# The even gate-weight loads convert on the way, in GpSimd's DMA queue

### Which function is being tuned?

```python
xn = layernorm(x)                                    # x: (8, 2048, 2048)
# FFN weight, from two sets of 4 planes of 2048 x 2048
soft = sigmoid(pweight) - sigmoid(nweight)
weight = einsum('oin,n->oi', soft, exps * sigmoid(mask_weight)) * scale[0]
g = silu(einsum('bsi,oi->bso', xn, weight) + bias)
# attention: q, k, v = silu(xn @ w_qkv.T); scan over blocks of 256 tokens -> out
out = norm_w * (out * rsqrt(mean(out * out, -1) + 1e-6))
gate = sigmoid(einsum('bnf,of->bno', xn, w_gate))    # 16 heads of 128 columns
s = einsum('bno,fo->bnf', gate * out, w_out)
return x + s * g
```

### What does the change do?

For even heads the load goes straight into the bf16 buffer wg_sb, converting on the way, and is issued by GpSimd; there is no cast on VectorE. Odd heads keep the load into the f32 buffer and the cast, and that load now waits for the cast two heads back (the former one that used the buffer).

```diff
         def emit_wg_load(h):
             b = h % 2
-            tok_wgl[h] = sch.op("Q", (lambda h: lambda e: e.dma_start(
-                out=wg_f32[:].rearrange("p (c j) -> p c j", j=HD),
-                in_=wgateT_ap[h].rearrange("(c p) j -> p c j", p=128)))(h),
-                waits=[tok_wg.get(h - 1),
-                       tok_xn if h < 2 else None], inc=True, sem="wgf")
-            tok_wg[h] = sch.op("V", (lambda h, b: lambda e: e.tensor_copy(
-                out=wg_sb[b][:], in_=wg_f32[:]))(h, b),
-                waits=[tok_wgl[h], tok_gmm.get((h - 2, NTG - 1)),
-                       tok_xn if h < 2 else None], inc=True)
+            if h % 2 == 0:
+                tok_wg[h] = sch.op("G", (lambda h, b: lambda e: e.dma_start(
+                    out=wg_sb[b][:].rearrange("p (c j) -> p c j", j=HD),
+                    in_=wgateT_ap[h].rearrange("(c p) j -> p c j", p=128)))(h, b),
+                    waits=[tok_gmm.get((h - 2, NTG - 1)),
+                           tok_xn if h < 2 else None], inc=True, sem=f"wg{b}")
+            else:
+                tok_wgl[h] = sch.op("Q", (lambda h: lambda e: e.dma_start(
+                    out=wg_f32[:].rearrange("p (c j) -> p c j", j=HD),
+                    in_=wgateT_ap[h].rearrange("(c p) j -> p c j", p=128)))(h),
+                    waits=[tok_wg.get(h - 2),
+                           tok_xn if h < 2 else None], inc=True, sem="wgf")
+                tok_wg[h] = sch.op("V", (lambda h, b: lambda e: e.tensor_copy(
+                    out=wg_sb[b][:], in_=wg_f32[:]))(h, b),
+                    waits=[tok_wgl[h], tok_gmm.get((h - 2, NTG - 1)),
+                           tok_xn if h < 2 else None], inc=True)
```

### Where does the old version spend its time?

How to read it: one execution, slowest core, us unless ns; L and a number is a source line. 1 busy time by engine, 2 the same in 40 slices (tenths; PEclk the granted TensorE clock), 3 DMA queues, 4 the chain that set the end, 5 groups by cost and what they waited for, 6 DMA issues and landing times.

```text
span 2480.8 us, 22567 instructions; the slowest of 8 cores (2459.6 to 2480.8 us)
## 1 busy us (share of the span) xinstructions
PE 1623.2 (65%) x7787; PEld 765.4 (31%) x7928; DVE 882.6 (36%) x1629; ACT 559.1 (23%) x827; POOL 173.2 (7%) x292
## 2 busy tenths in 40 slices
PE   1110634434436999568888888888888888367986
PEld 1110211211212444233444334433343434123432
DVE  4555353453452000113333333333333332624454
ACT  2215354454453111321111111111111111100000
POOL 0002121222220000000000000000000000110000
PEclk9999867767768999789999999999999999578998
DMA  8229788989984111201122222222222110399554
GB/s 187 102 68 143 145 137 149 165 134 170 164 139 101 39 39 39 60 11 25 33 43 43 43 43 43 43 43 43 43 43 43 28 32 1 103 200 180 170 162 152
DMA packets 145937, 220.14 MB, mean 89 GB/s; under 512 B 41248, under 2 KB 82208, under 8 KB 141728
## 3 DMA queue, kind: packets, MB, share of 16 engines
q0 software_dynamic: 102912, 100.68, 29.5%
q1 hardware_dynamic: 42912, 118.00, 14.4%
HBM read 277.37 MB, written 41.94 MB: 129 GB/s over the span
## 4 chain that ended last, share of the span: by engine, by line
PE 45%; DMA 25%; DVE 12%; issue 9%; ACT 6%; SPq 1%; POOL 1%; DVEq 0%; ACTq 0%; POOLq 0%
PE pfA L586 28%; DMA wg_f<-wgateT 10%; DMA pnbg<-nwT 7%; DMA xT_fc<-xT 5%; PE pfA L459 4%; PE pS L459 4%; ACT sq_b L731 2%; DVE sT_b L682 2%; PE pT L618 2%; DMA wout_sb<-woutT 2%; DVE mneg_c L197 1%; DVE s L917 1%; DVE s L911 1%; PE pS L734 1%; PE pS L670 1%
## 5 line engine op out<-in xcount | busy, mean ns | idle before, releaser
L586 PE MATMUL pfA<-xnT,wq_sb 128*128 128x512 bf16 x2993 | 712.7, 390 | 54.6 <-ACT q_dim L602 42.2
L586 PEld LDWEIGHTS pfA<-xnT,wq_sb 128*128 128x128 bf16 x3072 | 299.1, 100 | 407.8 <-issue 89.9
L361 PE MATMUL pfA<-xnT,wg_sb 128*128 128x512 bf16 x502 | 141.4, 448 | 366.6 <-ACT gate_stA L371 298.1
L682 DVE TENSOR_TENSOR sT_b<-pS,decT_all 128x512 bf16<-128x512 f32 x128 | 88.4, 690 | 321.2 <-PE pS L670 321.2
L361 PEld LDWEIGHTS pfA<-xnT,wg_sb 128*128 128x128 bf16 x512 | 56.0, 111 | 451.7 <-issue 411.7
L404 ACT ACTIVATE sgp<-pnbg 128x1024 bf16<-128x1024 bf16 x128 | 135.1, 1056 | 230.8 <-DVE Wacc L419 198.0
L739 DVE SCALAR_TENSOR_TENSOR O_st<-pO,csb,gate_h 128x256 bf16<-128x256 f32 x128 | 61.8, 483 | 308.0 <-ACT sq_b L731 300.8
L903 PE MATMUL pfA<-O_sb,wout_sb 128*128 128x512 bf16 x502 | 127.6, 410 | 49.3 <-DVE s L911 38.3
L409 ACT ACTIVATE sgn<-pnbg 128x1024 bf16<-128x1024 bf16 x128 | 134.2, 1048 | 57.5 <-DMA pnbg<-nwT 56.9
L425 DVE SCALAR_TENSOR_TENSOR Wacc<-sgp,cpos,Wacc 128x1024 f32<-128x1024 bf16 x96 | 123.3, 1284 | 10.4 <-DVE sgp L413 0.5
L245 PE MATMUL pT<-id_bf,xntok 128*128 128x128 bf16 x256 | 29.8, 309 | 146.9 <-DVE xntok L234 146.9
(11 more groups left out here) (106 smaller groups left out, 1495.1 us busy)
## 6 DMA issues: line engine op xcount, KB each, us to landing
pnbg<-pwT POOLq DMA_DIRECT2D x128, 256.0 KB, 12.9
pnbg<-nwT POOLq DMA_DIRECT2D x128, 256.0 KB, 13.4
wq_sb<-wqkvT POOLq DMA_DIRECT2D x16, 1536.0 KB, 14.1
xtile<-x SPq DMA_DIRECT2D x16, 1024.0 KB, 5.0
xT_fc<-xT SPq DMA_DIRECT2D x16, 1024.0 KB, 7.9
outT<-outb SPq DMA_DIRECT2D x64, 256.0 KB, 2.6
gate_scr<-gate_stA SPq DMA_DIRECT2D x16, 512.0 KB, 8.3
g_scr<-g_st SPq DMA_DIRECT2D x64, 128.0 KB, 1.8
```

Of the source, the lines that this page charges most:

```text
L361: r = e.matmul(pbank[:], wg_sb[b][:, fc * HD:(fc + 1) * HD], xnT[:, fc * T + tg * 512: fc * T + tg * 512 + 512], start=(fc == 0), stop=(fc ...
L586: r = e.matmul(pfA[par][:], wq_sb[hb][:, fc * 384 + sel * 128: fc * 384 + (sel + 1) * 128], xnT[:, fc * T + tg * 512: fc * T + tg * 512 + ...
L682: tst = sch.op("V", (lambda h, jp: lambda e: e.tensor_tensor(out=sT_b[:, jp * 512:(jp + 1) * 512], in0=pS[jp][:], in1=decT_all[:, h * 512: ...
```

### How fast was the old version?

| | before |
|---|---|
| time, median of 2 | 2486.47 us |
| time of the profiled execution | 2482.87 us |
| its span on the slowest core | 2480.8 us |
| PE, DVE, ACT, POOL busy, share of the span | 65%, 36%, 23%, 7% |
| 240 to 780 us: PE, DVE, ACT busy | 236.1, 238.5, 255.1 us |
| 240 to 780 us: DMA share, granted clock | 0.87, 0.72 |
| idle time of DVE before the gate-weight casts (L346) | 244.7 us in 15 waits |
| idle time of PE before L361, released by ScalarE | 298.1 us in 14 waits |
| gate-weight load, issue to landing | 6.2 / 17.3 / 19.1 us (min, median, max) |

### What happened to the run time?

The edit saved 0.9% of the run time.

| | before | after |
|---|---|---|
| time, median | 2486.66 us | 2464.57 us |
| ratio to the kernel before, with its 95% interval | | 0.991 [0.9887, 0.9933] |
| time of the profiled execution | 2482.87 us | 2451.63 us |
| its span on the slowest core | 2480.8 us (core 0) | 2449.8 us (core 1) |
| first FFN matmul, median of the 8 cores | 790.3 us | 763.9 us |

The medians are over all executions, while the ratio leaves out those in which the cores of one die ran slow at a lower clock. The gain is 22 us, 17 to 28 by the interval, well under 2%. In the profiled executions the stage that the change touches ends 26.4 us earlier (790.3 to 763.9). What follows it is as it was: from the first FFN matmul to the end it takes 1684.9 us before (795.9 to 2480.8, core 0) and 1682.4 us after (767.4 to 2449.8, core 1).

What follows compares the result with a forecast made beforehand. The prediction took VectorE's wait for the gate weight, then the pnbg transfers, to bound a step. Even steps 30 us and step 0 9 us, less about 7 for converting loads, made 32 us: 2453 us, range 2430 to 2471.

Steps and rivals of the forecast that it cites:

- That VectorE's stand bounds a step, and that its end is worth far less than its length: Even steps: removing VectorE's 17 us wait for the gate weight gives back 5 us each, 30 us over six pairs.
- The price of the converting load: Loads of even heads: as many short packets, half the bytes written; none to 2 us each, 0 to 14 us.
- Step 0, counted as 9 us gained: Step with head 0 and chunk 2: VectorE's 9.31 us wait for the second load goes, counted as 9 us.
- The sum: Whole change: 39 us less from even steps and step 0, about 7 given back for converting loads: 32 us.
- The way to a slower kernel: Converting load holds pnbg's queue 17 us, 12 beyond the spare, seven times: about 2570 us; slower by over 2%, chance 0.04.

### Why was the prediction right, and where it was off by a step?

The main cause of the outcome: the limit of this stage is its transfers. A step prepares one chunk of the FFN weight and computes one gate head; step 0 is the first, with head 0 and chunk 2, and twelve later steps are compared, from the load of gate weight 3 to that of gate weight 15. Of the 452 us that they took before, the DMA engines were busy for 0.90, so 409 us were transfer work. The busy share of full DMA engines reads 1.05 here, so by this sum the transfers alone need about 389 us. The change freed VectorE from 141 us of standing at the casts of gate weights, and the twelve steps got only 31 us shorter, because in the even steps the DMA engines were full (1.05 over an even step). With every cast moved behind its chunk, so that no step has a stand, the twelve took 390 us, which is that floor; with half of the plane transfers left out a step without a stand fell from 33.5 to about 24 us. And step 0, from which 9 us were forecast, became 6 us longer.

**That VectorE's stand bounds a step, and that its end is worth far less than its length.** Right. The forecast was that 17 us taken out of an even step give back 5. Measured, the twelve steps went from 452.3 to 421.1 us, 5.2 us for each of six pairs. With only the even casts moved behind their chunks and no converting load at all they took 420.0 us, so this is where the gain comes from.

**The price of the converting load, estimated at 0 to 14 us, 7 in the sum.** Over-sized. With the converting loads the twelve steps took 421.1 us, with plain f32 loads and late casts 420.0 us: 1 us for six of them, which is within the spread of the runs. A converting load landed 15.8 us (median) after its issue, the f32 load that remains 15.1. The profile counts 57632 packets under 512 B instead of 41248, which is 2048 for each of eight loads. The Trainium skill, "DMA: Bandwidth & Descriptors", section Specifications, puts the least size for full rate at 512 B and says that smaller ones make the DMA engine read, modify and write; a row of this load is 256 B when written. Whether that happens here no run shows; if it does, it has no cost that can be measured beside the plane transfers.

**Step 0, counted as 9 us gained.** This is the step that failed. The end of step 0 moved from 288.1 to 294.3 us: 6 us lost, 15 us short of the forecast. The prediction looked only at VectorE's 9.31 us wait for the load of gate weight 2 and overlooked where the new load stands in GpSimd's list: for head 2 it comes ahead of chunk 2's planes and waits until head 0's matmuls are done. GpSimd stood for 29.2 us (28 to 31 on all eight cores), and the DMA share was 0.01 from 240 to 254 us. With that load moved behind the chunk's planes step 0 ended at 282.4 us, 12 us earlier, which is a gain of 6 over the kernel before. So of the 15 us, 12 are this hold and 3 are a gain that was counted too high: even without the hold 6 us came, not 9. With plain loads and only the even casts moved, where GpSimd has no such wait, it was 2 us (285.9). With head 0's weight loaded before chunk 1, so that GpSimd's wait is down to 2.3 us, step 0 ended at 273.4 us and the kernel took 2442.84 us, ratio 0.9823. The Trainium skill, same page, section "Anatomy of one DMA", says that a wait for a semaphore happens on the issuing sequencer and not in the DMA engines. The trace agrees: the issues behind the waiting one all came after 254 us.

**The sum.** 32 us forecast, 22 measured: 8 us more from the twelve steps than forecast net of the converting loads (31 against 23), 15 us less from step 0, and 1 to 2 us more from the rest of the stage. That adds up to 26 us, which is what the profiled pair shows at the first FFN matmul; the timed ratio gives 17 to 28 us. The forecast of 2453 us was 12 us too low, and the measured 2464.57 lies in the range up to 2471. (32 us off 2486.47 make 2454; the microsecond is a slip.) That it came so near is in part luck: a price counted 7 us too high for the converting loads made up for about half of the 15 us missed in step 0.

**The way to a slower kernel: a converting load that holds the queue for 17 us.** It did not come. GpSimd's list was held once, for 29.2 us, by a wait and not by the load's packets.

### What carries over to other kernels?

Before you price an idle engine at the length of its wait, multiply share by length for the transfers of the stretch and divide by what the share reads when it is full: that estimates the floor. Here it was 389 us of 452, and the order with no stand left took 390. An instruction with a wait that is moved into another engine's list holds everything behind it there, so look at the first rounds, where the pipeline is not yet filled and the wait is real. A cast placed behind the work that doesn't need it did more than a load of another form: ratio 0.984 with the casts of the even heads alone moved, against 0.991 with the same heads' loads converting, and 0.9704 with all casts from head 2 on moved.

### What did the runs show of the hardware that was not expected?

- The DMA share read 1.05 over 387 us in the order with no stand left, and 1.03 to 1.07 over single steps of 34 to 37 us at that level. A forecast that took 1.0 for full underestimated the idle time, 13 us instead of 32, and with it the gain of moving every cast behind its chunk (2410.36 us measured, 2427 to 2437 forecast).
- Converting f32 rows of 512 B to bf16 rows of 256 B on the way cost nothing that could be measured beside the planes (421.1 against 420.0 us in twelve steps).
- One load that waited in GpSimd's list ahead of the plane loads held them all for 29.2 us, and the DMA share fell to 0.01 for 14 us of that.
